# Graph layer and expert FFN on one core: another split of the degree count, whole gathers for the last superblocks, type one-hots on ScalarE

**Profiler page.** One profiled execution on the slowest core, in us unless ns is written; L12 is line 12 of the kernel. 1 busy time (PEld: TensorE's weight loads), 2 busy tenths in 40 slices (PEclk: granted clock), 3 DMA queues, 4 the chain that ended last, 5 costly groups with the idle time before them and its releaser, 6 DMA issues.

```text
span 2030.2 us, 34715 instructions
## 1 busy us (share of the span) xinstructions
PE 1940.5 (96%) x13129; PEld 1766.1 (87%) x13130; DVE 897.1 (44%) x2024; ACT 678.7 (33%) x1384; POOL 1398.8 (69%) x1402
## 2 busy tenths in 40 slices
PE   5993998999999999999999999999999999999998
PEld 5992887888899899889989989988998998898888
DVE  4555544344444444444444444444444444444342
ACT  2802232233323323333333333333233233333445
POOL 3822777777777777777777777777777777777600
PEclk8555898999999999999999999999999999999999
DMA  7216543443444344344344434434434443444300
GB/s 235 82 29 198 184 120 105 122 121 99 125 121 122 106 122 119 104 125 122 104 125 120 120 104 121 121 104 123 122 107 119 123 120 104 121 120 113 88 12 6
DMA packets 96806, 231.47 MB, mean 114 GB/s; under 512 B 24617, under 2 KB 45351, under 8 KB 96729
## 3 DMA queue, kind: packets, MB, share of 16 engines
q0 software_dynamic: 65856, 182.73, 32.8%
q1 hardware_dynamic: 30058, 46.73, 7.2%
q10 hardware_dynamic: 815, 1.16, 0.2%
HBM read 217.08 MB, written 13.44 MB: 114 GB/s over the span
## 4 chain that ended last, share of the span: by engine, by line
PE 84%; POOL 9%; issue 3%; DMA 1%; DVE 1%; ACT 1%; SPq 0%; POOLq 0%; DVEq 0%
PE z L693 31%; PE y L723 16%; PE agg L738 15%; PE pr L747 8%; PE y L618 7%; POOL H L386 6%; PE y L669 3%; POOL R L386 3%; PE y L660 2%; PE z L645 1%; PE y L681 1%; PE y L661 1%; DMA H<-h_table,src 1%; DMA h_table<-big 1%; PE y L715 0%
## 5 line engine op out<-in xcount | busy, mean ns | idle before, releaser
L386 POOL DMA_INDIRECT H<-h_table,src x784 | 785.1, 1001 | 309.3 <-issue 235.4
L386 POOL DMA_INDIRECT R<-r_table,typ x588 | 601.7, 1023 | 202.5 <-issue 202.5
L548 ACT ACTIVATE h<-z,bns 128x256 f32<-128x256 f32 (+1 forms) x864 | 416.7, 539 | 903.1 <-PE z L693 900.7
L1069 DVE SCALAR_TENSOR_TENSOR acc<-y,wg,acc 128x256 f32<-128x256 f32 x392 | 173.4, 480 | 575.2 <-PE y L723 575.1
L738 PE MATMUL agg<-S,H 128*86 128x64 f32 x4704 | 397.9, 243 | 0.0
L738 PEld LDWEIGHTS agg<-S,H 128*86 128x86 f32 x4704 | 393.9, 160 | 0.1
L693 PE MATMUL z<-hT,big 128*128 128x256 f32 (+1 forms) x1728 | 386.3, 368 | 2.2 <-ACT h L548 2.2
L723 PE MATMUL y<-big,h 128*128 128x256 f32 x1568 | 378.2, 382 | 1.7 <-DVE lg L1032 1.6
L693 PE MATMUL z<-h,big 128*128 128x256 f32 (+1 forms) x1728 | 376.6, 361 | 0.4
L693 PEld LDWEIGHTS z<-h,big 128*128 128x128 f32 x1728 | 306.6, 192 | 36.2 <-ACT h L548 1.0
L723 PEld LDWEIGHTS y<-big,h 128*128 128x128 f32 x1568 | 292.0, 190 | 41.5 <-issue 1.9
(11 more groups left out here) (163 smaller groups left out, 990.9 us busy)
## 6 DMA issues: line engine op xcount, KB each, us to landing
H<-h_table,src POOLq DMA_INDIRECT x784, 2.8
tb<-in_typ_row SPq DMA_DIRECT2D x25, 448.0 KB
R<-r_table,typ POOLq DMA_INDIRECT x588, 2.8
h_table<-big SPq DMA_DIRECT2D x7, 910.0 KB, 8.3
big<-in_x SPq DMA_DIRECT2D x7, 896.0 KB, 10.9
big<-in_w SPq DMA_DIRECT2D x8, 768.0 KB, 4.4
acc<-in_x SPq DMA_DIRECT2D x22, 256.0 KB, 3.8
out<-acc SPq DMA_DIRECT2D x22, 256.0 KB
```

What stands on the lines that cost most here:

```text
L386: pool.indirect_dma_start(out=ring[:, slot, b * DX:(b + 1) * DX], out_offset=None, in_=tab, in_offset=bass.IndirectOffsetOnAxis(ap=ix[:, J ...
L548: last = s_.activation(o[:, m, 0:wide_], z_[:, m, 0:wide_], ACT.Relu, bias=bns[:, l, 1, c:c + 1], scale=bns[:, l, 0, c:c + 1])
L1069: last = v.scalar_tensor_tensor(out=acc[:, g % 3, t, :], in0=b[:, t * D:(t + 1) * D], scalar=wg[:, t, e_:e_ + 1], in1=acc[:, g % 3, t, :], ...
```

**Starting point.**

| engine | busy us | share of the span |
|---|---|---|
| TensorE (PE) | 1940.5 | 96% |
| its weight loads (PEld) | 1766.1 | 87% |
| GpSimd (POOL) | 1398.8 | 69% |
| VectorE (DVE) | 897.1 | 44% |
| ScalarE (ACT) | 678.7 | 33% |

**Task.**

```python
h = layernorm(x)                                # h_hc: h as 4 blades of 64
m = clifford_linear(h_hc[src] * r_hc[edge_type], msg_w, msg_b)
gate = sigmoid(r[edge_type] @ gate_w.T + gate_b)
deg_src = segment_sum(1, src); deg_dst = segment_sum(1, dst)
m = m * gate * maximum(deg_src[src] * deg_dst[dst], 1) ** -0.5
x = x + clifford_linear(h_hc + segment_sum(m, dst), upd_w, upd_b)
f = layernorm(x)
w = softmax(f @ Wr + br)                        # one weight per expert
h1 = relu(bn(f @ W1[e] + b1)); h2 = relu(bn(h1 @ W2[e] + b2))
x = x + sum over e of w[e] * (h2 @ Wo[e] + bo[e])
```

**Patch.** The low part of a source index has 128 values and the high part 49, so the counts arrive in the layout in which they are used. The last ten superblocks (186 to 195) gather all four blocks of relation rows; the relation buffer, of the same size, is a ring of 45 blocks. The one-hots of the types move to ScalarE, in five instructions: four of |type - row| and one of max(0, 1 - that). Statistics of the last 7 of 49 tiles move from ScalarE to VectorE, within the count.

```diff
-    LO, HI = 64, 2 * NT
...
-        oh_lo = [part(HB * LO // 2).bitcast(bf16).rearrange("p (c b) -> p c b", b=HB) for i in range(2)]
-        oh_hi = [part(HB * HI // 2).bitcast(bf16).rearrange("p (c b) -> p c b", b=HB) for i in range(2)]
+        oh_lo = [part(HB * P // 2).bitcast(bf16).rearrange("p (c b) -> p c b", b=HB) for i in range(2)]
+        oh_hi = [part((HB * NT + 1) // 2).bitcast(bf16)[:, 0:HB * NT].rearrange("p (c b) -> p c b", b=HB) for i in range(2)]
...
-                            last = pe.matmul(ps_bins, oh_lo[h][:, :, b], oh_hi[h][:, :, b],
+                            last = pe.matmul(ps_deg, oh_lo[h][:, :, b], oh_hi[h][:, :, b],
...
-                pe.wait_ge(deg_bins, 1)
-                pe.matmul(ps_deg, ident[0:LO, :], deg_lo[:, 0:HI:2], start=True, stop=False)
-                pe.matmul(ps_deg, half, deg_lo[:, 1:HI:2], start=False, stop=True).then_inc(deg_mm, 1)
...
-                            for oh, part_, m in ((oh_hi[h], hi_b, HI), (oh_lo[h], lo_b, LO)):
+                            for oh, part_, m in ((oh_hi[h], hi_b, NT), (oh_lo[h], lo_b, P)):
...
-                onehots(first, HIT)
-
-                dve.wait_ge(oh_used, 2 + 2 * HIT)
-                v.tensor_copy(deg_lo, ps_bins).then_inc(deg_bins, 1)
+                onehots(first, (first + HIT) // 2)
+                if XS < NT:
+                    dve.wait_ge(ld_x[XC - 1], 16)
+                    for t in range(XN):
+                        last = v.bn_stats(xst[:, t, :], xall[:, XS + t, 0:D])
...
+                onehots((first + HIT) // 2, HIT)
...
-                for t in range(NT):
+                for t in range(XS):
                     link(s_.activation(sq, xall[:, t, 0:D], ACT.Square, bias=mean[:, t:t + 1],
...
+def ring(nsb, whole):
+    owner, at, place = [-1] * RB, 0, []
+    for j in range(nsb):
+        k = SB if j >= whole else GB
+        at = 0 if at + k > RB else at
+        place.append((at, k, max(owner[at:at + k])))
+        owner[at:at + k] = [j] * k
+        at += k
+    return place
...
-                            pool.wait_ge(prod, r - NR + 1)
-                            gather(rtab, R, gr, typ, r, r % NR, GB)
+                            pool.wait_ge(prod, PLACE[r][2] + 1)
+                            gather_r(r)
...
-                    if not isinstance(J, int) or J + 1 < NSB:
+                    if not isinstance(J, int) or J + 1 < WHOLE:
                         rel_pe(J + 1, j + 1)
...
-                    v.tensor_tensor(OH[:, J % 2, :, :], tb[:, c % 3, at_:at_ + P].unsqueeze(1).to_broadcast([RT, 4, P]),
-                                    iota_t[:, :].unsqueeze(2).to_broadcast([RT, 4, P]), ALU.is_equal).then_inc(oh_t, 1)
...
+                def types_act(J):
+                    if J >= WHOLE:
+                        return
+                    c = J // TC
+                    act.wait_ge(tb_ld[c % 3], 32 * (c // 3 + 1))
+                    if J > 1:
+                        act.wait_ge(rel_full, J - 1)
+                    at_ = (J % TC) * P
+                    for k in range(4):
+                        last = s_.activation(OH[:, J % 2, k, :], tb[:, c % 3, at_:at_ + P], ACT.Abs, bias=iota_t[:, k:k + 1])
+                    last.then_inc(oh_far, 1)
+                    act.wait_ge(oh_far, J + 1)
+                    s_.activation(OH[:, J % 2, :, :], OH[:, J % 2, :, :].bitcast(fp32), ACT.Relu, scale=-1.0, bias=1.0).then_inc(oh_t, 1)
...
+                            if p in EARLY:
+                                for J in early[EARLY.index(p)]:
+                                    types_act(J + 2)
+                            if p in LATE and late:
+                                for J in late[LATE.index(p)]:
+                                    types_act(J + 2)
                             if p == "s0":
                                 norm_act(g + 1)
```

More of the change, by code:

```diff
@@ L16 @@
 NH = 8
-NR = 15
+RB = 45
 GB = 3
@@ L50, in sizes @@
     assert n < nt * P
+    whole = ends[pairs[-1]] if pairs else nsb
     alike = [g for g in pairs if g + 2 in pairs and ends[g + 1] - ends[g] == step == ends[g + 2] - ends[g + 1]]
     loop = range(alike[0], alike[-1] + 1) if alike else range(0)
-    return nt, nsb, groups, ends, step, loop
+    return nt, nsb, groups, ends, step, loop, whole
+def ring(nsb, whole):
[7 more added lines that the diff above has]
+    return place
 def build(nc, a, out, n, e, nrel):
@@ L58, in build @@
     ALU, ACT, AX = mybir.AluOpType, mybir.ActivationFunctionType, mybir.AxisListType
-    NT, NSB, GROUPS, END, STEP, LOOP = sizes(n, e)
+    NT, NSB, GROUPS, END, STEP, LOOP, WHOLE = sizes(n, e)
+    PLACE = ring(NSB, WHOLE)
+    NR = RB // GB
     NG = len(GROUPS)
@@ L64, in build @@
     RT = nrel // 4
+    XC = 7 if NT % 7 == 0 else 1
+    XN = NT // XC
+    XD = (4 * XN + 6) // 7
+    XS = NT - XN if XC > 1 else NT
     T = 2 * P
     HB = max(h for h in range(1, 29) if NB % (2 * h) == 0)
-    LO, HI = 64, 2 * NT
-    IC = max(LO, HI)
     ds = bass.ds
@@ L72, in build @@
     span = [wide[g] + wide[g + 1] if g + 2 < NG else 512 for g in range(NG)]
-    early_r, early_h = min(NR, NSB), min(NH, NSB)
+    early_r, early_h = min([j for j in range(NSB) if PLACE[j][2] >= 0] + [NSB]), min(NH, NSB)
     burst = min(END[1], NSB - 1) if NG > 1 else 0
-    NTC = -(-NSB // TC)
+    NTC = -(-WHOLE // TC)
     RT_PARTS = ((0, RT // 16 * 16), (RT // 16 * 16, RT))
@@ L95, in build @@
         H = sb("H", [P, NH, SB * DX])
-        R = sb("R", [P, NR, GB * DX])
+        R = sb("R", [P, RB * DX])
         RH = sb("RH", [RT, 4, DX], f32r)
@@ L146, in build @@
         lg = sb("lg", [P, 2, NE])
-        Rflat = R[:, :, :].rearrange("p a b -> p (a b)")
+        Rflat = R[:, :]
         cut = [SB * DX, SB * DX + NB, SB * DX + NB + 2 * SB, SB * DX + NB + 3 * SB, SB * DX + NB + 3 * SB + SB * T]
@@ L160, in part @@
             return hflat[:, at[0] - words:at[0]]
-        oh_lo = [part(HB * LO // 2).bitcast(bf16).rearrange("p (c b) -> p c b", b=HB) for i in range(2)]
-        oh_hi = [part(HB * HI // 2).bitcast(bf16).rearrange("p (c b) -> p c b", b=HB) for i in range(2)]
-        oh_at = at[0] - HB * HI
-        iota_cb = part(HB * IC // 2).bitcast(bf16).rearrange("p (c b) -> p c b", b=HB)
-        dst_i = part(NB).bitcast(i32)
+        oh_lo = [part(HB * P // 2).bitcast(bf16).rearrange("p (c b) -> p c b", b=HB) for i in range(2)]
+        iota_cb = part(HB * P // 2).bitcast(bf16).rearrange("p (c b) -> p c b", b=HB)
+        oh_hi = [part((HB * NT + 1) // 2).bitcast(bf16)[:, 0:HB * NT].rearrange("p (c b) -> p c b", b=HB) for i in range(2)]
+        dst_i = Rflat[:, 4 * D:4 * D + NB].bitcast(i32)
         lo_b = S[:, :, :, :].rearrange("p a b c -> p (a b c)")[:, 0:NB // 2].bitcast(bf16)
@@ L170, in build @@
         hi_i = hflat[:, NB:2 * NB].bitcast(i32)
-        assert 2 * NB <= oh_at + HB * HI // 2
+        assert 2 * NB <= HB * P
         rext = part(4 * DX).rearrange("p (k c) -> p k c", k=4)
@@ L178, in build @@
         ones0 = h2flat[0:1, 3 * D:3 * D + P]
-        half = hgB[0:LO, 0, 0:P]
-        deg_lo = hgB[0:LO, 0, P:P + HI]
         bo4 = carry[0:4 * NE, 1, 0, :]
@@ L190, in build @@
         sq = hgA[:, 0, :]
+        xst = hgB[:, 0, 0:6 * XN].rearrange("p (t c) -> p t c", c=6)
+        xmv = hgB[:, 0, 6 * XN:8 * XN].rearrange("p (t c) -> p t c", c=2)
         gbc = gwb[:, D:D + 1]
@@ L199, in build @@
         Yp = ctx.enter_context(nc.psum_tensor("y", [P, 2, 512], fp32))
-        ps_bins = Yp[0:LO, 0, 0:HI]
-        ps_deg = Yp[:, 0, 256:256 + NT]
+        ps_deg = Yp[:, 0, 0:NT]
         ps_base = Yp[:, 1, 0:NSB]
         ps_flag = Yp[0:1, 1, 256:256 + P]
-        XC = 7 if NT % 7 == 0 else 1
-        XN = NT // XC
-        XD = (4 * XN + 6) // 7
         HIT = NB // (2 * HB)
@@ L218, in build @@
         w2_zero, zeroed, dd_in, row_ready = (sem(x) for x in ("w2_column", "sums_zeroed", "dd_in", "row_ready"))
+        oh_far = sem("type_distances")
+        x_stats = sem("x_stats")
         nm_in, nm_ready = sem("nm_in"), sem("nm_ready")
-        deg_bins, deg_mm = sem("deg_bins"), sem("deg_mm")
         tb_ld = [sem(f"types_loaded{i}") for i in range(3)]
@@ L241, in build, with rows, gathered @@
         g_gath = [sem(f"g_gathered{g}") for g in range(NG)]
+        def rows(J):
+            return R[:, PLACE[J][0] * DX:(PLACE[J][0] + PLACE[J][1]) * DX]
+        def gathered(J):
+            return sum(16 * PLACE[j][1] for j in range(J % NR, J + 1, NR))
         class Ring:
@@ L331, in _ @@
                     if g + 3 < NTC:
-                        sp.wait_ge(oh_t, TC * (g + 1))
+                        sp.wait_ge(oh_t, min(TC * (g + 1), WHOLE))
                         load_types(g + 3)
@@ L357, in _ @@
                 pool.memset(ones0, 1.0)
-                pool.memset(half, 0.0)
                 pool.memset(ident[:, :], 0.0).then_inc(pool_own, 1)
-                pool.iota(iota_t[:, :], pattern=[[RT, 4]], base=0, channel_multiplier=1,
```

(85 more changed lines are left out.)

**Effect.** New time over old: 0.9681, so faster.

The changed kernel takes 1969.4 us (four runs, 1968.35 to 1971.6) against 2034.13 us for the kernel before in the same comparison: ratio 0.9681, 95% interval 0.9658 to 0.9705. That is 64.7 us less. The profiled execution has a span of 1966.5 us (2030.2 before).

A forecast was written before the change was run, and what follows sets the result against it. Bounds: TensorE's degree count until about 162 us, GpSimd's gathers from 187 to about 525 us, then TensorE. Terms: -48 - 1.5 - 9 - 2 = -60, giving 1972 us, range 1952 to 1998.

The forecast's parts named there:

- its largest term: Degree count at the start: 49 instead of 98 moving columns take the count to 86 us, 48 less.
- the term for the last superblocks: Last ten superblocks: dropped relation matmuls save 11 us on TensorE, ten more GpSimd gathers take back perhaps 2; -9 us.
- The count, forecast -49.5 us with what hangs on it: Degree count at the start: -48 us, and -1.5 us for the copy and two matmuls behind it that go.
- the load of 128 columns would then set the pace at 110 ns: Degree count: with 49 moving columns at 86 ns, the 128-column load counts, taken as 110 ns from router matmuls.
- VectorE at 106 ns: Degree count: VectorE needs 2.97 us for 28 columns of edges, 106 ns each.
- strongest opposite case: Load plus moving columns pace the count, 147 us (+12); ScalarE's one-hots delay evictions (+25); 2050 us; slower overall given 0.07.
- The start of the gathers moves by all of it: Start of node gathers: moves by the count's 48 and 1.5 us in full, as early relation gathers hold nothing up.
- The one-hots on ScalarE, forecast 0 for ScalarE and -2 us through GpSimd: Type one-hots: some 2 us per superblock on ScalarE cost 0; gathers that ran long beside VectorE may save 2 us early.

**Why the prediction was right, and which of its steps were not.**

**The main cause.** The degree count at the start was paced by the moving columns of its 784 matmuls, and halving them let everything behind it start 52 us earlier. With that split as the only change the kernel took 1982.75 us, 48.7 us less than the 2031.42 us of the kernel before; the whole change took 64.7 us off. With 98 moving columns put back behind the new 128-column load, a matmul took 175 ns again (172 in the kernel before) and the kernel 2017.91 us, 48.5 us more than the changed kernel. The prediction was 1972 us and the time 1969.4; the mechanism of its largest term held. That the sum came this close is in part luck: the count and the one-hots gave 2.5 and 4.5 us more than forecast, the start of the gathers lost 6 us that the forecast had not, and the two halves of the term for the last superblocks were both too large, with opposite signs.

**The count, forecast -49.5 us with what hangs on it, measured -52.0 us.** The argument was: 31 matmuls in 5 us at a granted clock of 0.69 and of 0.50 alike, so the array's clock is not the limit; each of the 98 columns costs 1.75 ns. The changed kernel has 49 in 5 us at 0.73 and at 0.50, and the run with 98 columns gave 1.78 ns a column. Mis-sized was the next step, that the load of 128 columns would then set the pace at 110 ns, taken from float32 router matmuls. The changed kernel's bf16 loads of 128 allow 93 ns or less. The pace was that of the hand-over between VectorE, which makes 28 one-hots in 2.02 + 0.87 = 2.89 us, and TensorE, which uses them in 2.77 us: two rounds of 28 take 5.77 us, 103 ns a matmul, with short waits on both sides. VectorE's share is shown by seven tiles of statistics put between its one-hots: TensorE waits 3.30 us right behind them, and without them the degrees are read 2.4 us earlier. The prediction had VectorE at 106 ns, just under the load; so the term came out nearly the same for another reason.

**The load is not a cost per column.** The prediction's strongest opposite case, load and moving columns adding up to 147 us of count, fell. Cutting the moving columns to 49 behind the old 64-column load gave 124 ns with TensorE never idle, so there the 64-column load was the limit, and the load of twice as many columns was the faster one (93 ns or less). The Trainium skill's page "TensorE: Matmul & The Clock Gate", section "Weight-path perf modes — Fast Weight Load (FWL) and DoubleRow", says that the fast load is on when the number of weights is 128 and the type is not FP32; these runs agree, with 124 ns against at most 93 ns, though no run tells the fast load from another reason. So both halves of the 128 by 49 split were needed: 49 moving columns behind a load of 64 bring the kernel only to 1995.09 us, the whole split alone to 1982.75 us. The price that the prediction put on this case, 2050 us, is also below its own terms: 2031.5 + 12 + 25, less 1.5, 9 and 2, is 2056 us.

**"The start of the gathers moves by all of it": wrong by 6 us.** The degrees were ready 52.0 us earlier, the first node gather came 46.1 us earlier. The prediction had read from the old trace that the early relation gathers end long before the node table, and held that they would hold nothing up. VectorE, busy 48.24 of the 50 us from 50 to 100 us (27.33 before), stretches those gathers. From the timeline of the changed kernel:

```profile
50.49 2.02 DVE L933 TENSOR_TENSOR H<-H,S 128x3584 bf16<-128x3584 bf16 x1
50.92 2.41 POOL L404 DMA_INDIRECT R<-r_table,typ  x1 [0.30 <-issue]
...
52.76 0.87 DVE L933 TENSOR_TENSOR H<-H,hT 128x1372 bf16<-128x1372 bf16 x1 [0.25 <-PE y L678]
53.55 2.02 DVE L933 TENSOR_TENSOR H<-H,S 128x3584 bf16<-128x3584 bf16 x1
53.64 2.75 POOL L404 DMA_INDIRECT R<-r_table,typ  x1 [0.30 <-issue]
...
113.54 15.54 SPq L333 DMA_DIRECT2D h_table<-big  x7
...
132.14 0.95 POOL L404 DMA_INDIRECT R<-r_table,typ  x1 [0.30 <-issue]
...
140.62 7.58 SPq L338 DMA_DIRECT2D big<-in_w  x2
141.34 0.94 POOL L404 DMA_INDIRECT H<-h_table,src  x1 [8.26 <-issue]
```

A gather that takes 0.94 us alone takes 2.4 to 2.75 us beside the one-hots, so the relation gathers end at 133 us instead of 116.6 us and share the DMA engines with the node table's store. That store, from its first issue to the first gather that needs it, takes 141.34 - 113.54 = 27.8 us; before it had the engines to itself and took 187.44 - 165.58 = 21.9 us. The other runs bear this out. With 49 moving columns behind the load of 64 and with 98 behind that of 128, the relation gathers were over before the store began, and it took 21.9 us in both; with the split as the only change it shared the engines again and took 28.3 us. The 8.26 us of "issue" in front of the gather are this wait: the weights that wait for the same store are issued at 140.62.

**Statistics of seven tiles on VectorE** were not in the sum. VectorE's work had come onto the path of the count: with the split as the only change, and so with all statistics on ScalarE, the degrees were read at 107.95 us instead of 110.37 us, still right behind the count, and the first node gather came at 139.4 us instead of 141.3 us. This part of the change costs about 2 us there.

**The last ten superblocks, forecast -9 us, measured -8.8 us.** With three gathered blocks kept to the end the kernel took 1978.22 us, and in the traces 9.7 of 9.9 us of difference arise from the first of the ten superblocks on. The path was right, TensorE being the limit there, but the term came out right by two errors that cancel. The prediction took 11 us off, 1.15 us a superblock, and gave 2 us back for ten more gathers. A superblock without its relation matmuls saved 0.97 us: from the start of the eight expert matmuls ahead of them to the start of the sums it is 1930.90 - 1928.13 = 2.77 us before and 1871.05 - 1869.25 = 1.80 us after. The 1.15 us were counted from the first relation matmul, and some of that time the sums need as well, behind the expert matmuls. And GpSimd's ten more gathers (its last one starts at 1862.38 us instead of 1846.83) did no harm.

**The one-hots on ScalarE, forecast 0 for ScalarE and -2 us through GpSimd, measured -6.5 us.** With them back on VectorE the kernel took 1975.89 us. ScalarE took on 15.1 us of work per 72.1 us, and TensorE stayed busy for all of it: in the whole profile its matmuls of these layers wait 1.9 us for ScalarE. The term was too small. In the traces 5.65 of 6.9 us are made before 357 us, mostly while gathers are the limit. Of these 3.4 us are an earlier end of TensorE's last wait for a product, with a gather stream that is 4 us earlier by then, which is the way through GpSimd that was forecast. The other 2.2 us the prediction did not have: behind that wait TensorE runs the same 235 matmuls in 36.50 instead of 38.72 us, at a mean granted clock of 0.94 instead of 0.88. GpSimd gathers through this stretch with nothing but the 0.3 us between two gathers, so the 4 us are in the gathers themselves, all but 0.6 us that are there at the first node gather. Whether the clock behaves so in each execution is not shown.

The parts measured one by one, 48.7 + 8.8 + 6.5 = 64.0 us, less the 2 us of the statistics, come to 62 of the 64.7 us. The interval of each ratio is about 4 us wide to either side, and the kernel before took 2034.13 us beside the changed kernel and 2031.42 us beside the others, so 2.7 us are within the noise. In the traces there is a part that no run explains: between two target updates twenty groups apart the kernel with the split alone takes 1445.58 us and the changed kernel 1440.64 us. Without the whole gathers that stretch is 1.05 us longer than in the changed kernel, and with the one-hots on VectorE 1.1 us; the remaining 2.8 us stay open.

**What to carry to other kernels.**

Before resizing an accumulating one-hot product, find out which of its three paces binds, the load, the moving columns or the engine that makes the operands: here the moving columns did, and a full-width bf16 stationary operand loaded faster than one of half the width, so the wide side belonged on the stationary operand, and what then bound was the hand-over with the engine that makes the operands. Shortening a serial start-up by 52 us gave 46 because work that had hidden under it, slowed by an engine that had become busy, ran into the next step; after such a cut, look at what had been resting in the gap. An engine that is busy a third of its time can take work over from one that is not the limit either, and gain by it, if that work holds up the engine that is the limit.

**What the runs showed of the hardware.**

- A bf16 load of 128 stationary columns with 56 bytes from column to column let a matmul start every 93 ns or less; a load of 64 such columns, every 124 ns. Moving columns spaced the same way cost 1.75 to 1.78 ns each, and 31 of their matmuls went in 5 us whether the granted clock was at its lower level throughout (0.50) or at the higher one for part of the time (0.69). That the spacing is the reason was not tried; the Trainium skill's page "SBUF — State Buffer", section "Door 1: The DMA port swizzle", says that accesses which cross to a new 16-byte line pay a penalty, and as no run here has the columns packed, none shows it.
- GpSimd's indirect gathers take 0.94 us alone and 2.4 to 2.75 us beside VectorE's elementwise instructions with two SBUF inputs; the two gathers that ran beside its statistics (one SBUF input), at 70.96 and 72.21 us of the changed kernel, took 0.95 us. The Trainium skill's page "SBUF — State Buffer", section "Who interferes with whom", says that such an instruction contends with a GpSimd instruction that reads SBUF; the trace agrees, as the gathers read their indices there, though no run shows that this reading is what contends.
- A store of 7 pieces of 910 KB from SBUF to HBM took 21.9 us in the three traces in which no gather ran beside it, and 27.8 to 28.3 us in the four in which relation gathers did.
